# Attention on whole float32 operands, and shared-expert tiles with stationary weights and paired outputs

## What was changed

It has two parts. In attention the operands of every product are kept whole in float32, with no high and low halves: `attT`, `qkT`, `v`, `probT` and `wqkv` are single tiles, each product is one float32 matmul, VectorE's subtractions for the low halves go, and one addition instead of two takes the output. In the shared tiles the weights are the stationary operand and the tokens move: one step makes one of the two 128-wide blocks of the hidden layer for two token tiles (256 columns), for both projections, so that the result is already transposed; the transposes of `hid` and ScalarE's copies `hidT` go for these tiles. Every second step makes the outputs of two tiles in one bank, and one VectorE instruction adds them.

```diff
+WIDE_BUFS = 6
...
-ATTN_IN_ONLY = ([(48 + 4 * c, "qk", c) for c in range(4)] + [(51 + 4 * c, "qk_high", c) for c in range(4)]
-                + [(54 + 4 * c, "qk_low", c) for c in range(4)] + [(66 + 2 * c, "v", c) for c in range(4)]
-                + [(70 + 4 * c, "v_high", c) for c in range(2)] + [(73 + 4 * c, "v_low", c) for c in range(2)])
-PARTS = {ROUTE: sorted(NORM_PARTS + ROUTE_ONLY, key=lambda p: p[0]),
+ATTN_IN_ONLY = ([(45 + 5 * c, "qk", c) for c in range(4)] + [(48 + 5 * c, "qk_out", c) for c in range(4)]
+                + [(64 + 2 * c, "v", c) for c in range(4)] + [(68 + 4 * c, "v_out", c) for c in range(2)])
...
-        wqkv_hi = sb("wqkv_hi", [P, 3 * D], F32R)
-        wqkv_lo = sb("wqkv_lo", [P, 3 * D], F32R)
+        wqkv = sb("wqkv", [P, 3 * D])
...
-        attT_hi = sb("attT_hi", [P, S], F32R)
-        attT_lo = sb("attT_lo", [P, S], F32R)
+        attT = sb("attT", [P, S])
         prob = sb("prob", [P, 2, S])
-        qkT_hi = sb("qkT_hi", [P, 2, S], F32R)
-        qkT_lo = sb("qkT_lo", [P, 2, S], F32R)
-        v = sb("v", [P, T, 2, D], F32R)
-        probT_hi = sb("probT_hi", [P, 2 * 4 * P], F32R)
-        probT_lo = sb("probT_lo", [P, 2 * 4 * P], F32R)
+        qkT = sb("qkT", [P, 2, S])
+        v = sb("v", [P, T, D])
+        probT = sb("probT", [P, 2 * 4 * P])
...
         def hidden_of(g, c):
+            if TILES[g][1] == SHARED:
+                n = shared_no(g)
+                return wide[:, (n // 2 * 2 + c) % WIDE_BUFS, n % 2 * P:(n % 2 + 1) * P]
...
-                if what == "qk_high":
+                if what == "qk_out":
                     act.wait_ge(qk_ps, 4 * b + k + 1)
-                    nc.scalar.activation(qkT_hi[:, k // 2, half(k % 2)], ps[:, qk_bank(k), :], ACT.Identity,
-                                         bias=bias_qk[:, k // 2:k // 2 + 1]).then_inc(qk_hi_done, 1)
-                if what == "v_high":
+                    nc.scalar.activation(qkT[:, k // 2, half(k % 2)], ps[:, qk_bank(k), :], ACT.Identity,
+                                         bias=bias_qk[:, k // 2:k // 2 + 1]).then_inc(qk_done, 1)
+                if what == "v_out":
                     act.wait_ge(v_ps, 2 * b + k + 1)
-                    nc.scalar.copy(v[:, 4 * k:4 * k + 4, 0, :], ps[:, v_bank(k), :].rearrange("p (t d) -> p t d", d=D)
-                                   ).then_inc(v_hi_done, 1)
+                    nc.scalar.copy(v[:, 4 * k:4 * k + 4, :], ps[:, v_bank(k), :].rearrange("p (t d) -> p t d", d=D)
+                                   ).then_inc(v_done, 1)
...
                     m, h = k // 2, k % 2
-                    pe.wait_ge(lnT_lo_done, 2 * n + 2)
+                    pe.wait_ge(attT_done, 2 * b + h + 1)
                     if k == 0:
+                        pe.wait_ge(small_hi, 1)
                         wait_last_side_bank(pe, (ATTN_IN, b))
+                    if k == 1:
+                        pe.wait_ge(attT_done, 2 * b + 1)
                     if k == 3:
-                        pe.wait_ge(qk_lo_done, 4 * b + 1)
-                    ws, hs = slice(m * D, (m + 1) * D), half(h)
-                    split_matmul(ps[:, qk_bank(k), :], wqkv_hi[:, ws], wqkv_lo[:, ws], attT_hi[:, hs], attT_lo[:, hs]
-                                 ).then_inc(qk_ps, 1)
+                        pe.wait_ge(qk_done, 4 * b + 1)
+                    nc.tensor.matmul(ps[:, qk_bank(k), :], wqkv[:, m * D:(m + 1) * D], attT[:, half(h)],
+                                     start=True, stop=True).then_inc(qk_ps, 1)
                 if what == "v":
                     c = k // 2
                     if k % 2 == 0:
-                        pe.wait_ge(qk_lo_done, 4 * b + 2 + c)
+                        pe.wait_ge(qk_done, 4 * b + 2 + c)
                     for t in range(2 * k, 2 * k + 2):
-                        ts = slice(t * P, (t + 1) * P)
-                        last = split_matmul(ps[:, v_bank(c), t % 4 * D:(t % 4 + 1) * D], attT_hi[:, ts], attT_lo[:, ts],
-                                            wqkv_hi[:, 2 * D:3 * D], wqkv_lo[:, 2 * D:3 * D])
+                        last = nc.tensor.matmul(ps[:, v_bank(c), t % 4 * D:(t % 4 + 1) * D], attT[:, t * P:(t + 1) * P],
+                                                wqkv[:, 2 * D:3 * D], start=True, stop=True)
...
+            def shared_products(i, u, j):
+
+                q, c = j // 2, j % 2
+                wait(lnT_lo_done, 2 * u + q // (T // 4) + 1)
+                if i >= 2:
+                    wait(hid_done, i - 1)
+                tokens = slice(2 * q * P, 2 * (q + 1) * P)
+                hi, lo = (w[:, tokens] for w in lnT_of(u))
+                for part in range(2):
+                    at = E * W_EXPERT + part * F + c * P
+                    last = split_matmul(ps[:, MID_BANK + i % 2, part * F:(part + 1) * F],
+                                        weights[:, at + MID_HI:at + MID_HI + P], weights[:, at + MID_LO:at + MID_LO + P],
+                                        hi, lo)
+                last.then_inc(mid_ps, 1)
...
-                    wait(hidT_done, g + 1)
+                if slot == RESULTS and g0 <= g < g1 and TILES[g][1] == EXPERT:
+                    wait(hidT_done, expert_no(g) + 1)
                     if g > 0:
                         wait_y_read(pe, g - 1)
                     for c in range(FC):
                         last = nc.tensor.matmul(ps_y, hidden_of(g, c), out_weights_of(g, c), start=c == 0, stop=c == FC - 1)
                     last.then_inc(y_ps, 1)
+                if slot == RESULTS and g0 <= g < g1 and TILES[g][1] == SHARED and TILES[g][2] % 2 == 1:
+
+                    wait(hid_done, g + 1)
+                    if g > 1:
+                        wait_y_read(pe, g - 2)
+                    for n in range(2):
+                        for c in range(FC):
+                            last = nc.tensor.matmul(ps_pair[:, n * D:(n + 1) * D], hidden_of(g - 1 + n, c),
+                                                    out_weights_of(g, c), start=c == 0, stop=c == FC - 1)
+                    last.then_inc(y_ps, 2)
...
-                        split_matmul(score_bank(i)[:, ks], qkT_hi[:, 0, qs], qkT_lo[:, 0, qs],
-                                     qkT_hi[:, 1, ks], qkT_lo[:, 1, ks], stop=ks.stop < (i + 1) * P)
+                        nc.tensor.matmul(score_bank(i)[:, ks], qkT[:, 0, qs], qkT[:, 1, ks],
+                                         start=True, stop=ks.stop < (i + 1) * P)
...
-                            last = both_matmul(ps[:, O_BANK + q % 2, 0:2 * D], probT_of(m)[0][:, js],
-                                               probT_of(m)[1][:, js], v[:, j].rearrange("p w d -> p (w d)"),
-                                               start=j == 0, stop=j == q)
+                            last = nc.tensor.matmul(ps[:, O_BANK + q % 2, 0:D], probT_of(m)[:, js], v[:, j, :],
+                                                    start=j == 0, stop=j == q)
...
                     dve.wait_ge(silu_done, i + 1)
-                    if i >= 2:
-                        dve.wait_ge(turned_ps, HIDDEN_TURN[i - 2] + 1)
-                    nc.vector.tensor_tensor(hid[:, i % 2, :], silu[:, i % 2, :], ps[:, MID_BANK + i % 2, F:2 * F], ALU.mult
+                    if TILES[i][1] == SHARED:
+                        n = shared_no(i)
+                        to = wide[:, n % WIDE_BUFS, :]
+                        if n >= WIDE_BUFS:
+                            dve.wait_ge(y_ps, pair_end(n - WIDE_BUFS) + 1)
+                    else:
+                        to = hid[:, i % 2, :]
+                        if i >= 2 and TILES[i - 2][1] == EXPERT:
+                            dve.wait_ge(turned_ps, HIDDEN_TURN[i - 2] + 1)
+                    nc.vector.tensor_tensor(to, silu[:, i % 2, :], ps[:, MID_BANK + i % 2, F:2 * F], ALU.mult
                                             ).then_inc(hid_done, 1)
                 g = i - RESULTS_LAG
                 if g0 <= g < g1:
                     u, kind, j = TILES[g]
-                    to = x[:, (u % UNITS) * T + j % T, :]
-                    if kind == SHARED and slot == RESULTS:
+                    if kind == SHARED and slot == RESULTS and j % 2 == 1:
                         dve.wait_ge(y_ps, g + 1)
-                        nc.vector.scalar_tensor_tensor(to, ps_y, 0.5, to, ALU.mult, ALU.add).then_inc(shared_added, 1)
+                        to = x[:, u % UNITS * T + j - 1:u % UNITS * T + j + 1, :]
+                        nc.vector.scalar_tensor_tensor(to, ps_pair.rearrange("p (t d) -> p t d", d=D), 0.5, to,
+                                                       ALU.mult, ALU.add).then_inc(shared_added, 1)
...
-                if i >= 3:
-                    add_low(b, i - 3)
-                if i >= 2:
-                    mark(nc.vector.reciprocal(rinv[:, i - 2:i - 1], rsum[:, i - 2:i - 1]))
-                if 1 <= i <= T:
-                    for c in range((i + 3) // 4):
-                        m = pt_chunk(i - 1, c)
```

(127 more changed lines are left out.)

7 lines of the change are left out of this document (4 added, 3 removed).

## The computation

```python
x = x + 0.5 * ffn(layernorm(x))
x = x + attn(layernorm(x))
x = x + 0.5 * ffn(layernorm(x))

# attn
q, k, v = split(x @ W_qkv.T + b_qkv)               # 3 x 128
y = softmax(causal(q @ k.T) / sqrt(128)) @ v
# ffn: 8 experts, 2 for each token, and a shared expert
gates = sigmoid(top-2 scores of x @ router)
routed_in = x[None] * gates[:, :, None]
out = sum_e (silu(routed_in @ w_in[e]) * (routed_in @ w_swiglu[e])) @ w_out[e]      # 128 -> 256 -> 128
shared = (silu(x @ w_in_shared.T) * (x @ w_swiglu_shared.T)) @ w_out_shared.T
```

## Where the time went without the edit

| | us |
|---|---|
| median of 3 runs | 624.0 (622.9 to 626.91) |
| the profiled execution, its own time | 624.76 |
| its span in the trace | 623.0 |
| PE busy | 539.0 (87%), 3529 instructions |
| PEld (weight loads) busy | 460.9 (74%) |
| DVE busy | 410.8 (66%), 1538 instructions |
| ACT busy | 366.7 (59%), 1104 instructions |
| POOL busy | 292.0 (47%) |
| granted TensorE clock, mean | 0.964 |

### One profiled run, no edit

One profiled execution on the slowest core, in us unless ns is written; L12 is line 12 of the kernel. 1 busy time (PEld: TensorE's weight loads), 2 busy tenths in 40 slices (PEclk: granted clock), 3 DMA queues, 4 the chain that ended last, 5 costly groups with the idle time before them and its releaser, 6 DMA issues.

```text
span 623.0 us, 12250 instructions
## 1 busy us (share of the span) xinstructions
PE 539.0 (87%) x3529; PEld 460.9 (74%) x3529; DVE 410.8 (66%) x1538; ACT 366.7 (59%) x1104; POOL 292.0 (47%) x291
## 2 busy tenths in 40 slices
PE   2468897997889899889999798999798979999993
PEld 2356786876778788678788687887587869888882
DVE  4578858659568876577775778675788574445453
ACT  3145575754665677445776355875365758876751
POOL 1067642178777310177510377500577137747154
PEclk9989999988999999979999989999799989998997
DMA  8911221523421220311220322221122124373243
GB/s 238 323 34 52 81 69 32 157 72 98 122 56 53 61 77 6 80 43 53 85 74 0 86 52 71 62 65 46 56 52 76 53 90 132 99 207 90 65 116 101
DMA packets 76560, 52.72 MB, mean 85 GB/s; under 512 B 5968, under 2 KB 72400, under 8 KB 76496
## 3 DMA queue, kind: packets, MB, share of 16 engines
q1 hardware_dynamic: 68304, 35.14, 19.9%
q0 software_dynamic: 8192, 16.79, 9.1%
HBM read 26.35 MB, written 25.56 MB: 83 GB/s over the span
## 4 chain that ended last, share of the span: by engine, by line
PE 63%; DVE 18%; issue 8%; ACT 5%; DMA 3%; POOL 2%; SPq 1%; POOLq 0%; ACTq 0%; DVEq 0%
PE ps L898 13%; PE ps L770 10%; PE ps L771 9%; PE ps L772 9%; PE ps L919 6%; PE ps L777 4%; PE ps L776 3%; PE ps L954 3%; DVE hid L1205 3%; PE ps L914 3%; POOL gath L587 2%; PE ps L796 2%; DVE tiles_f L1129 2%; ACT silu L697 2%; DVE top_at L1089 1%
## 5 line engine op out<-in xcount | busy, mean ns | idle before, releaser
L898 PEld LDWEIGHTS ps<-weights_out,hidT 128*128 128x128 f32 x992 | 147.2, 196 | 51.3 <-issue 25.8
L898 PE MATMUL ps<-weights_out,hidT 128*128 (+1 forms) x992 | 161.9, 287 | 17.9 <-DVE x L1213 16.5
L1205 DVE TENSOR_TENSOR hid<-silu,ps 128x256 f32<-128x256 f32 x248 | 103.8, 418 | 89.0 <-ACT silu L697 87.5
L587 POOL DMA_INDIRECT gath<-slot_out,slot x128 | 122.5, 957 | 80.1 <-issue 60.7
L697 ACT ACTIVATE silu<-ps 128x256 f32<-128x256 f32 x248 | 95.4, 385 | 95.9 <-PE ps L772 95.1
L565 POOL DMA_INDIRECT slots<-xg,slot x128 | 127.3, 994 | 45.6 <-issue 38.0
L717 ACT COPY hidT<-ps 128x256 f32<-128x256 f32 x248 | 92.8, 374 | 56.0 <-PE ps L919 49.9
L576 POOL TENSOR_TENSOR xg<-ln,gate 128x1024 f32<-128x1024 f32 x16 | 30.0, 1895 | 176.4 <-DVE gate L1119 155.3
L919 PE MATMUL ps<-ident,hid 128*128 128x128 f32 x496 | 97.3, 278 | 6.1 <-DVE hid L1205 6.1
L770 PE MATMUL ps<-weights,rowsT_hi 128*128 x184 | 89.3, 485 | 11.0 <-DVE rowsT_lo L1001 10.7
L1001 DVE TENSOR_TENSOR rowsT_lo<-ps,rowsT_hi 128x128 fp32r<-128x128 f32 x184 | 52.9, 288 | 65.0 <-ACT rowsT_hi L719 63.8
(11 more groups left out here) (137 smaller groups left out, 992.4 us busy)
## 6 DMA issues: line engine op xcount, KB each, us to landing
xs<-slots SPq DMA_DIRECT2D x40, 256.0 KB
slot_out<-yb SPq DMA_DIRECT2D x8, 768.0 KB, 4.4
slot_out<-yb SPq DMA_DIRECT2D x8, 704.0 KB, 4.4
x<-in_L_attn_x SPq DMA_DIRECT2D x4, 512.0 KB, 6.8
slots<-yb SPq DMA_DIRECT2D x4, 512.0 KB, 6.4
slots<-xg,slot POOLq DMA_INDIRECT x128
gath<-slot_out,slot POOLq DMA_INDIRECT x128
out<-x SPq DMA_DIRECT2D x8, 256.0 KB, 4.0
```

The costliest lines, as they stand in the source:

```text
L587: nc.gpsimd.indirect_dma_start(out=gath[:, u % 2, t, k, :], out_offset=None, in_=y_d[u % 2][:, :], in_offset=bass.IndirectOffsetOnAxis(ap= ...
L898: last = nc.tensor.matmul(ps_y, hidden_of(g, c), out_weights_of(g, c), start=c == 0, stop=c == FC - 1)
L1205: nc.vector.tensor_tensor(hid[:, i % 2, :], silu[:, i % 2, :], ps[:, MID_BANK + i % 2, F:2 * F], ALU.mult).then_inc(hid_done, 1)
```

## A guess before measuring

The prediction took TensorE to bound the kernel where the change acts. Shared tiles 12 us, output bank 7 and attention 1 made 20 us less than 624.0, so 604 us, 8 in 10 between 593 and 615.

## Timing with the edit

Run time went up by 0.54%.

The changed kernel takes 628.2 us (625.4 to 631.2, 8 runs) against 624.9 for the kernel before (8 runs here): the ratio is 1.0054, with an interval of 1.0031 to 1.0077. Forecast were 604 us. The profiled execution took 625.44 us, its span is 623.7.

The account below looks back on a forecast made before the run.

Parts of the forecast that it names:

- TensorE bounds the kernel where the change acts: Pure shared tiles: TensorE is never idle there, and two tiles take 2.82 us, 1.41 each.
- The shared tiles' saving: Shared tiles: transposes go, 0.22 us less; six split products cost 0.03 more; 0.19 us a tile, 12 us over 64.
- The single output bank: Shared-tile outputs: TensorE waited 15.9 us for VectorE's addition; one addition for two tiles takes away about half, 7 us.
- Attention: next to nothing: Attention units: whole float32 products cost 2.5 us more, other terms offset this; net 0.6 us less per unit.
- The strongest way to slower: Shared tiles: six unhidden loads a tile cost 0.19 us, not 0.12; 27 us more, 631 us; chance of slower 0.05.

## Review

### Why the prediction was wrong

The main cause of the measured 628.2 us is that TensorE's work in the shared tiles was cut where something else ended last. At three of the four places where eight shared tiles meet an attention unit (the boundaries), the routing of a later unit runs under the tiles as a serial chain, mostly on VectorE, and attention's second step stands behind the chain's end, the slots, in TensorE's program order. TensorE came earlier and stood 2.6 us for the member mask (the chain's middle, 0.56 before) and 4.0 to 4.6 for the slots, and after such gaps it was granted 1.2 GHz of 2.4 for longer: at the second boundary 10 us in attention (0.85 over 33.66 us) instead of 7. In the profiled executions the three boundaries together grew from 136.6 to 146.4 us. These measurements carry it. With the shared-tile part alone the kernel took 629.7 us, slower than the 624.9 before. With the routing side work of the changed kernel issued at 1.1 times its pace it took 612.8, and the boundaries 133.4; the same edit took only 2.5 us off the boundaries of the kernel before. With unused matmuls in the two waits and nothing else it took 617.3, at a median clock of 0.9705 instead of 0.941. A smaller part is attention's own: with the attention part alone, the shared tiles as before, the boundaries took 139.8 us, and with the shared-tile part alone 142.8.

Point by point:

- "TensorE bounds the kernel where the change acts": this is the step that failed. For the 24 shared tiles at the boundaries the routing chain bounds, and their 14 us were 14 to 15.6 after the change. The step was read from two tiles near the end of the span, where TensorE is never idle, and carried over to all 64 shared tiles. The profile before had the warning: VectorE with 18% of the chain that ended last, and in the timeline gaps of 1.57 and 1.21 us at each boundary, both for an addition that stood behind routing steps in VectorE's queue.
- The shared tiles' saving, "0.19 us a tile, 12 us over 64 tiles": the size for one tile was a little low, 0.25 us measured (a pair every 2.32 us instead of 2.82). The count was wrong. The last 16 tiles saved 3.5 us (17.79 against 21.30 for 15 of them) and the end did not move with them: from the first of them to the end of the span it is 33.9 us after and 34.6 before. The end belongs to the last unit's gathers on GpSimd, one every 1.25 us or so, then the last landing and additions:

```profile
599.07 0.95 POOL gath L601
600.32 0.94 POOL gath L601
...
616.97 2.56 DMA gath<-slot_out,slot
```

  The first 16 tiles, under set-up work, took 40.3 us after 40.95. The 24 at the boundaries gained nothing at the first one (14.04 against 13.93 us) and lost 1.7 and 1.5 us at the others. Only the 8 ahead of the first attention unit, with no routing beside them, gained as forecast, 1.8 us (14.98 to 13.20).
- The single output bank, "about half of the wait for the addition, 7 us": the wait did go (16.5 us in all ahead of the outputs, under 2 after), and turned up as waits for the chain behind it, 16.9 us for the member mask (8.0 before) and 12.6 for the slots (none before). When a wait goes, the next one behind it takes its place, so its length alone is no saving.
- "Attention: next to nothing": the size of a whole product was right (0.86 us for 0.88 forecast), the gain of the whole part was put too low. With the attention part alone the kernel took 616.5 us, 8.6 less than before. Some 1.7 us came in each of the stretches with projections that ran at full clock, 0.9 in an attention unit at full clock.
- "The strongest way to slower": six weight loads a tile that don't hide behind their products. They hide, at 0.12 us a product. The kernel became slower in a way that was not named.

The clock was not in the sum at all. The Trainium skill, page "TensorE: Matmul & The Clock Gate", section "HAM oscillation — how this bites in real kernels", puts the price of time at 1.2 GHz at that time x (1 - 1.2/2.4), half of it. By that rule the fall from 0.964 to 0.941 of the mean clock, over some 625 us, is an estimated (0.059 - 0.036) x 625 = 14 us. The runs agree in direction and not in size: with the unused matmuls alone the kernel got 0.0295 of clock back and 10.9 us, where the rule would have 18. A likely reason, not shown, is that TensorE does not bound all of that time.

What stays open: the two parts alone gave -8.6 and +4.6 us, which add to 621, and together they gave 628. Part of the clock is in this, 0.9695 and 0.945 alone and 0.941 together, but no run here tells what more. In the profiled executions there is no such gap at the boundaries: they grew by 3.2 us with the attention part alone, by 6.2 with the shared-tile part alone and by 9.8 with both. The executions of one kernel differ by more than that, 613.9 to 622.1 us with the attention part alone. Nor did a run look into why a boundary sometimes keeps one stretch of low clock and sometimes not, in the same kernel: with the unused matmuls attention was at 1.00 at two of three boundaries and at 0.90 at the third.

One remedy was not tried. By the kernel's code, attention's second step does not read the slots. Its wait guards PSUM bank 7, which holds the chain's scores and ranks and which attention itself first writes two steps later, with its second block of outputs. No run moved the wait there.

### What to carry to other kernels

Read the chain and the waits at each place where a stage's work occurs, not at the place where it is cleanest; then multiply the saving by the number of places where that engine is what ends last. Look for the serial side work that runs under a stage: if the stage gets shorter, the side work has to be issued earlier by as much, or its consumer waits in program order and, as here, the granted clock can fall on top. A new pace has to fit the other side work too: issuing the routing at 1.1 times its pace gave 15 us on the changed kernel and cost 11 on the old one, where TensorE then waited for the value projection to leave its PSUM banks. And look at what a wait in program order guards: it may stand earlier than the first instruction that needs it.

### What the runs showed of the hardware

In the changed kernel TensorE stood still 2.6 us for the member mask at three boundaries; at two of them a stretch at 1.2 GHz followed, in which a pair's eight output records took 1.91 us instead of 1.06, and at one the clock stayed at 2.4. All three gaps of 4.0 to 4.6 us for the slots were followed by 1.2 GHz. With ten small unused matmuls in the first gap and sixteen in the second, the windows after the first gap were at 1.00 at all three boundaries (1.00, 0.76 and 0.77 without), and attention's at 1.00, 0.90 and 1.00 (0.85 each without). A kernel that has less TensorE work (528.6 us against 539.0) can so have a lower mean clock (0.942 against 0.964) and take longer.

In the chain, `tiles_f`, a copy of 8 elements a partition, took 1.82 us at the second boundary. It began at 351.87 and ended at 353.69, and GpSimd's two scalings of 128x1024 elements ran from 349.92 to 353.67. The same copy in the routing of another unit, in the same trace, took 0.26 us; there the next scaling began at 141.40.

```profile
137.37 0.26 DVE L1164 CAST tiles_f<-tiles_i 128x8 f32<-128x8 int32 x1
...
349.92 3.75 POOL L590 TENSOR_TENSOR xg<-ln,gate 128x1024 f32<-128x1024 f32 x2 [37.20 <-DVE gate L1154]
```

The Trainium skill, page "SBUF — State Buffer", section "SBUF: two separate sides", says that VectorE and GpSimd share one pair of ports, which whoever starts first holds for a whole instruction, and that of VectorE's instructions those in a two-port mode and those with two SBUF inputs need it. The two ends, 0.02 us apart, and the 0.26 us without a scaling beside it agree with that, if this copy is one of these; no run here took the scalings away to show it.
